# A fused Sobel and log-exp kernel: VectorE's four operations of a chunk in another order, and one row of each GpSimd addition moved to VectorE

### What does this kernel compute?

```python
# layer 0: depthwise 3x3 Sobel magnitude of the normed image
gx = conv(gn(x), kx)                       # kx = [[-1,0,1],[-2,0,2],[-1,0,1]]
gy = conv(gn(x), ky)                       # ky = [[1,2,1],[0,0,0],[-1,-2,-1]]
x = x + sqrt(gx * gx + gy * gy + 1e-8)
# layer 1: channel mix in the log domain
xr = relu(gn(x)) + 0.1
x = x + exp(einsum('bihw,ij->bjhw', log(xr), E)) + bias
```

### What does the change do?

- VectorE's order in step k was box k, root addition k-3, difference k, half sum k-1. It is now box k, root addition k-3, half sum k-1, difference k, and then the fourth row of the row addition of chunk k+2 (`last_row`, 256 elements).
- GpSimd adds three of the four rows of a chunk (768 elements in place of 1,024) from chunk 2 on, and waits for the difference p of chunk k-2 (`p_ready`) where it waited for the box of chunk k-2 (`box_done`).
- ScalarE's order in step k was square p k, square y k-3, square q k, root k-1. It is now square y k-3, root k-1, square p k, square q k.
- TensorE's order is what it was, but for the last chunk of an image, whose second half of the sum VectorE now does.

```diff
--- before.py
+++ after.py
...
@@ -264,10 +266,13 @@
                 nc.gpsimd.memset(t[:], v).then_inc(const_set, 1)
 
             def pair_rows(n, k, u):
-                if not (isinstance(k, int) and k < 2):
-                    pool.wait_ge(box_done, n * CH + k - 1)
-                nc.gpsimd.tensor_tensor(pair_sum[:, u, :, 1:W + 1], rows3(k), rows3(k, ahead=1),
-                                        ALU.add).then_inc(pairs_done, 1)
+                if isinstance(k, int) and k < 2:
+                    nc.gpsimd.tensor_tensor(pair_sum[:, u, :, 1:W + 1], rows3(k), rows3(k, ahead=1),
+                                            ALU.add).then_inc(pairs_done, 1)
+                    return
+                pool.wait_ge(p_ready, n * CH + k - 1)
+                nc.gpsimd.tensor_tensor(pair_sum[:, u, 0:ROWS - 1, 1:W + 1], rows3(k)[:, 0:ROWS - 1],
+                                        rows3(k, ahead=1)[:, 0:ROWS - 1], ALU.add).then_inc(pairs_done, 1)
 
             def finish(n, k, u):
                 pool.wait_ge(exped, n * CH + k + 1)
@@ -359,8 +364,21 @@
                 v.tensor_tensor(top_box[:, 0], top_pair[:, 0, 0:W + 1], top_pair[:, 0, 1:W + 2],
                                 ALU.add).then_inc(top_done, 1)
 
+            def last_row(n, k, u):
+
+                if isinstance(k, int) and k == EARLY - 1:
+                    dve.wait_ge(late_in, n * LATE_IN + LATE_IN)
+                if isinstance(k, int) and k == CH - 1:
+                    dve.wait_ge(padded, n * PADS + PADS)
+                    dve.wait_ge(halo_in, n * 32 + 32)
+                dve.wait_ge(box_done, n * CH + k - 1)
+                v.tensor_tensor(pair_sum[:, u, ROWS - 1:ROWS, 1:W + 1], rows3(k)[:, ROWS - 1:ROWS],
+                                rows3(k, ahead=1)[:, ROWS - 1:ROWS], ALU.add).then_inc(last_row_done, 1)
+
             def boxes(n, k, u):
                 dve.wait_ge(pairs_done, n * CH + k + 1)
+                if not (isinstance(k, int) and k < 2):
+                    dve.wait_ge(last_row_done, n * (CH - 2) + k - 1)
                 if isinstance(k, int) and k < 2:
                     dve.wait_ge(padded, n * PADS + PADS - 1 + k)
                 if not (isinstance(k, int) and k < 2):
@@ -407,23 +425,31 @@
                         top(n)
                     if k == 3:
                         add_root(n, 0, 0)
-                    p_difference(n, k, k % 2)
                     if k > 0:
                         add_squares(n, k - 1, k - 1)
+                    p_difference(n, k, k % 2)
+                    last_row(n, k + 2, k % 2)
 
                 def step(k, j, columns=BANK):
                     boxes(n, k, j % 2)
                     add_root(n, k - 3, (j + 1) % 4)
+                    add_squares(n, k - 1, (j + 3) % 4, columns)
                     p_difference(n, k, j % 2)
-                    add_squares(n, k - 1, (j + 3) % 4, columns)
-
-                with dve.Fori(0, CH // 4 - 2) as t:
+                    if not (isinstance(k, int) and k >= CH - 2):
+                        last_row(n, k + 2, j % 2)
+
+                with dve.Fori(0, (EARLY - 8) // 4) as t:
                     for j in range(4):
                         step(4 * t + 4 + j, j)
                 for j in range(4):
+                    step(EARLY - 4 + j, j)
+                with dve.Fori(EARLY // 4, CH // 4 - 1) as t:
+                    for j in range(4):
+                        step(4 * t + j, j)
+                for j in range(4):
                     step(CH - 4 + j, j, N if j == 3 else BANK)
                 add_root(n, CH - 3, 1)
-                add_squares(n, CH - 1, 3)
+                add_squares(n, CH - 1, 3, N)
                 add_root(n, CH - 2, 2)
                 add_root(n, CH - 1, 3)
 
@@ -545,8 +571,8 @@
 
             def root(n, k, z):
                 act.wait_ge(summed, n * CH + k + 1)
-                if not (isinstance(k, int) and k == CH - 2):
-                    act.wait_ge(pe_summed, n * PE_SUMS + (PE_SUMS if isinstance(k, int) and k == CH - 1 else k + 1))
+                if not (isinstance(k, int) and k >= CH - 2):
+                    act.wait_ge(pe_summed, n * PE_SUMS + k + 1)
                 a.activation(psum[z][:], psum[z][:], ACT.Sqrt, bias=eps_sobel[:, 0:1], scale=sx[:, 3:4]).then_inc(rooted, 1)
 
             def square_y(n, k, z):
@@ -558,24 +584,21 @@
             def phase_a(n, first=False):
                 pad(n, first)
                 for k in range(4):
+                    if k == 1:
+                        act.wait_ge(x_stat, n * X_STATS + X_STATS)
+                    if k == 3:
+                        square_y(n, 0, 0)
+                    if k > 0:
+                        root(n, k - 1, k - 1)
                     square_p(n, k, k % 2)
                     square_q(n, k, k)
-                    if k == 1:
-                        act.wait_ge(x_stat, n * X_STATS + X_STATS)
-                    if k > 0:
-                        root(n, k - 1, k - 1)
-                square_y(n, 0, 0)
 
                 def step(k, j):
+                    square_y(n, k - 3, (j + 1) % 4)
+                    root(n, k - 1, (j + 3) % 4)
                     if not (isinstance(k, int) and k >= CH - 2):
                         square_p(n, k, j % 2)
-                    square_y(n, k - 3, (j + 1) % 4)
-                    if isinstance(k, int) and k == CH - 1:
-                        root(n, k - 1, (j + 3) % 4)
-                        square_q(n, k, j)
-                    else:
-                        square_q(n, k, j)
-                        root(n, k - 1, (j + 3) % 4)
+                    square_q(n, k, j)
 
                 with act.Fori(0, CH // 4 - 2) as t:
                     for j in range(4):
@@ -655,13 +678,8 @@
             def sum_squares(n, k, z):
 
                 pe.wait_ge(q_squared, n * CH + k + 1)
-                if isinstance(k, int) and k == CH - 1:
-                    pe.wait_ge(pool_squared, n * 2 + 2)
-                for bank in range(1, BN):
-                    columns = slice(bank * BANK, (bank + 1) * BANK)
-                    i = nc.tensor.matmul(psum[z][:, columns], plus[:], p_buf[z % 2][:, columns], start=False, stop=True,
-                                         skip_group_check=True)
-                i.then_inc(pe_summed, 1)
+                nc.tensor.matmul(psum[z][:, BANK:N], plus[:], p_buf[z % 2][:, BANK:N], start=False, stop=True,
+                                 skip_group_check=True).then_inc(pe_summed, 1)
 
             def warm(count, z):
 
@@ -691,14 +709,12 @@
                     sum_squares(n, k - 1, k - 1)
                 with pe.Fori(0, CH // 4 - 2) as t:
                     for j in range(4):
-                        k = 4 * t + 4 + j
-                        q_difference(n, k, j)
-                        sum_squares(n, k - 1, (j + 3) % 4)
+                        q_difference(n, 4 * t + 4 + j, j)
+                        sum_squares(n, 4 * t + 3 + j, (j + 3) % 4)
                 for k in range(CH - 4, CH):
                     q_difference(n, k, k % 4)
                     if k < CH - 1:
                         sum_squares(n, k - 1, (k - 1) % 4)
-                sum_squares(n, CH - 1, 3)
                 pe.wait_ge(y_squared, n * CH + CH - 3)
                 warm(WARM_Y, 0)
                 pe.wait_ge(y_stat, n * Y_STATS + 3)
```

More of the change, by code:

```diff
@@ L124, in build @@
         pairs_done = sem("pairs_done")
+        last_row_done = sem("last_row_done")
+        pe_summed = sem("pe_summed")
         top_done = sem("top_done")
@@ L132, in build @@
         summed = sem("summed")
-        pe_summed = sem("pe_summed")
         rooted = sem("rooted")
@@ L150, in build @@
         LATE_LOADED = LATE // GROUP * 32
-        PE_SUMS = CH - 1
+        PE_SUMS = CH - 2
         X_STATS = 8
@@ L222, in _ @@
                 sp.wait_ge(pairs_done, n * CH + CH)
+                sp.wait_ge(last_row_done, n * (CH - 2) + CH - 2)
                 halos(n + 1)
```

### What does the profiler show before the change?

How to read it: one execution, slowest core, us unless ns; L and a number is a source line. 1 busy time by engine, 2 the same in 40 slices (tenths; PEclk the granted TensorE clock), 3 DMA queues, 4 the chain that set the end, 5 groups by cost and what they waited for, 6 DMA issues and landing times.

```text
span 4625.2 us, 45915 instructions
## 1 busy us (share of the span) xinstructions
PE 3578.7 (77%) x8032; PEld 1475.8 (32%) x8032; DVE 4422.9 (96%) x5200; ACT 3297.7 (71%) x3697; POOL 2377.0 (51%) x1064
## 2 busy tenths in 40 slices
PE   2877878788787887868778787787877878788786
PEld 0333323233232333323333233332323323233232
DVE  5999999999999999999999999999999999999998
ACT  1776767767677676777767677676776767767677
POOL 1455464554646446464553745537455464644646
PEclk9999999999999999999999999999999999999999
DMA  9056091651907429084380824709256191652706
GB/s 203 0 160 195 19 299 36 198 157 45 294 16 226 129 73 282 1 250 103 108 247 10 280 65 139 216 10 290 54 175 180 29 289 36 211 144 60 241 0 145
DMA packets 91882, 649.46 MB, mean 140 GB/s; under 512 B 17248, under 2 KB 19680, under 8 KB 19680
## 3 DMA queue, kind: packets, MB, share of 16 engines
q1 hardware_dynamic: 91872, 649.37, 48.6%
HBM read 270.76 MB, written 268.44 MB: 117 GB/s over the span
## 4 chain that ended last, share of the span: by engine, by line
DVE 42%; issue 36%; PE 8%; DMA 5%; DVEq 4%; ACT 2%; SPq 2%; POOL 0%; ACTq 0%; POOLq 0%
DVE box L369 10%; DVE bn L323 8%; DVE image L458 5%; DVE work L384 5%; DVE work L453 4%; DVE work L387 3%; DMA out<-image 2%; PE psum L640 2%; DMA image<-x 2%; PE psum L669 2%; DVE image L400 2%; DVE work L383 2%; DVE psum L395 2%; PE psum L650 1%; PE psum L662 1%
## 5 line engine op out<-in xcount | busy, mean ns | idle before, releaser
L269 POOL TENSOR_TENSOR pair_sum<-image 128x1024 f32 (+1 forms) x512 | 1218.0, 2379 | 1565.1 <-DVE box L369 1466.6
L640 PE MATMUL psum<-box,plus 128*128 128x512 f32 x2048 | 1119.2, 628 | 426.5 <-ACT psum L555 394.4
L274 POOL TENSOR_TENSOR image<-pair_sum,image 128x832 f32 (+1 forms) x512 | 1098.5, 2145 | 534.7 <-ACT pair_sum L599 533.3
L679 PE MATMUL psum<-work,mix 128*128 128x512 f32 x2048 | 1013.9, 619 | 396.0 <-ACT work L592 396.0
L540 ACT ACTIVATE work<-work 128x1024 f32<-128x1024 f32 x480 | 507.3, 1057 | 675.4 <-DVE work L384 389.4
L592 ACT ACTIVATE work<-work,shift,scale_y 128x1024 f32<-128x1024 f32 x512 | 633.1, 1240 | 303.8 <-DVE work L453 303.5
L650 PE MATMUL psum<-box,minus 128*128 128x512 f32 x1536 | 787.2, 594 | 0.0
L679 PEld LDWEIGHTS psum<-work,mix 128*128 128x128 f32 x2048 | 350.6, 190 | 1059.3 <-issue 1042.5
L369 DVE TENSOR_TENSOR box<-pair_sum 128x1028 f32<-128x1028 f32 x512 | 658.8, 1287 | 28.9 <-PE psum L648 18.2
L640 PEld LDWEIGHTS psum<-box,plus 128*128 128x128 f32 x2048 | 356.5, 192 | 986.0 <-ACT psum L555 734.3
L400 DVE SCALAR_TENSOR_TENSOR image<-psum,bias_sb,image 128x1024 f32 (+1 forms) x512 | 652.0, 1273 | 10.5 <-ACT psum L550 10.5
(11 more groups left out here) (59 smaller groups left out, 2335.1 us busy)
## 6 DMA issues: line engine op xcount, KB each, us to landing
out<-image SPq DMA_DIRECT2D x512, 512.0 KB, 8.0
image<-x SPq DMA_DIRECT2D x270, 512.0 KB, 8.3
late<-x SPq DMA_DIRECT2D x90, 1024.0 KB, 18.0
image<-late SPq DMA_DIRECT2D x90, 1024.0 KB, 10.3
image<-x SPq DMA_DIRECT2D x16, 1024.0 KB, 24.7
box<-x SPq DMA_DIRECT2D x30, 512.0 KB, 5.9
image<-box SPq DMA_DIRECT2D x15, 1024.0 KB, 9.1
image<-x SPq DMA_DIRECT2D x32, 64.0 KB, 2.2
```

The source lines that it names most:

```text
L269: nc.gpsimd.tensor_tensor(pair_sum[:, u, :, 1:W + 1], rows3(k), rows3(k, ahead=1), ALU.add).then_inc(pairs_done, 1)
L274: nc.gpsimd.tensor_tensor(rows(k, REST), exps[u][:, 0:REST], rows(k, REST), ALU.add).then_inc(final, 1)
L640: nc.tensor.matmul(dst, plus[:], box[:, r:r + BROWS, 1:W + 1], start=True, stop=False)
L679: i = nc.tensor.matmul(mix_psum[u][:, b * BANK:(b + 1) * BANK], mix[:], logs[u][:, b * BANK:(b + 1) * BANK], start=True, stop=True)
```

### How long did it take before?

| | before |
|---|---|
| time, median of 3 runs | 4628.84 us (4627.64 to 4634.36) |
| span of the profiled execution | 4625.2 us |
| busy: VectorE (DVE) | 4422.9 us, 96% |
| busy: TensorE (PE) | 3578.7 us, 77% |
| busy: ScalarE (ACT) | 3297.7 us, 71% |
| busy: GpSimd (POOL) | 2377.0 us, 51% |
| mean granted TensorE clock | 0.973 |
| one ScalarE square of p, L540 | 1057 ns (480 of them) |
| one ScalarE square of q, L544 | 1002 ns (512) |
| one ScalarE root, L550 | 1154 ns (512) |
| one GpSimd row addition, L269 | 2379 ns (512) |
| one VectorE difference p, L387 (odd chunks) | 2342 ns (256) |

### Faster or slower?

New time over old: 1.1102, so slower.

The changed kernel takes 5143.01 us (median; 5123.49 to 5147.48, 4 runs) against 4628.72 us before: ratio 1.1102, 95% interval 1.1082 to 1.1123. It is 514 us slower. The profiled execution took 5140.09 us with a span of 5138.2 us and a mean granted TensorE clock of 0.910.

What follows compares the result with a forecast made beforehand. The prediction took VectorE to bound phase A, then a two-step dependence ring of 11.15 us: 5.57 us a step against 5.48, about 0.1 us lost times 30 steps and 16 images, 45 us, giving 4675 us, range 4590 to 4840.

Steps and rivals of the forecast that it cites:

- the direction: Whole kernel: slower than before, chance 0.67; faster 0.2, within 0.2% 0.13.
- the ring: Phase A, square q of chunk k-1 to that of k+1 through VectorE, TensorE and ScalarE: 11.15 us for two steps.
- 5.57 us a step: Phase A: step length set by the dependences between engines, against a mean of 5.48 us before; about 0.1 us lost.
- if GpSimd goes first the box waits: Phase A, behind VectorE's last row: GpSimd's addition holds the box some 1.8 us, time near 5050 us; no chance given.

### Why was the prediction wrong?

The main cause of the loss is ScalarE's new order. It put the root of a chunk ahead of the squares of the next one, and so tied VectorE to TensorE in a ring over two steps: VectorE's half sum, difference, last row and box, TensorE's q and half sum, ScalarE's root, square of p and square of q, and the half sum again. With ScalarE's order alone put back, the kernel took 4607.24 us in place of 5143.01. VectorE's wait for the square of q shows it: 760 us in the changed kernel, 22 us before, 233 us with ScalarE's order put back.

**Right: the direction and the ring.** The prediction added the ring up to 11.15 us for two steps from durations of the kernel before, and expected that the time saved on the difference would return as VectorE's wait for the square of q. Where the TensorE clock was at its full level the two steps took 11.19 us. The difference did become free of GpSimd, 1.21 us in place of 2.58. None of it reached the time.

**Wrong: 5.57 us a step, because TensorE's part was taken at full clock.** The sum used 3.55 us for q and 1.0 us for TensorE's half sum, as the old trace had them, and didn't ask what the ring does to TensorE. Before, TensorE paused about 0.9 us in each step, for the square of y; in the ring it pauses 2.2 to 2.3 us once in two steps, for the box. In 59% of the pairs of steps (114 of 192) a stretch at half clock followed, and as TensorE is a link of the ring, it made the ring longer: such a pair took 12.88 us where no more than one of its boxes was held up by GpSimd. The mean pair was 12.35 us, 1.2 us above the sum, which over 14 pairs and 16 images is some 270 us, held-up boxes included. With the pause filled by two unused matmuls the kernel took 4880.48 us, 263 us less, and the pairs without a held-up box ran in 11.16 us. So the term that was mis-sized is TensorE's stretch of the ring, and with the 30 held-up boxes that came with the half clock it makes the larger half of the miss of 468 us.

**Wrong in kind: "if GpSimd goes first the box waits", told as a risk of all or nothing.** The forecast saw the two start almost together, let the box win in its likeliest case and priced the other case at about 5050 us. Both happen in one run, by place: inside its loops GpSimd mostly came 0.02 us behind the box; in its straight code behind the loops it started 0.08 us after the difference instead of 0.27, and held the box for 1.6 us, at the same chunks in every image. With GpSimd made to wait for the box the kernel took 5030.84 us, 112 us less; part of that is clock, as the time at half clock fell from 925 to 817 us. The time landed near the price of that risk, but for the most part by another way.

**Missing: the code.** The change splits VectorE's loop in two with four steps written out between. The forecast put no price on that. In the kernel before, the written-out steps alone (eight of them, which brought the same 81 instruction packets) cost 72 us (4700.0 us against 4627.52), as a pause of about 6 us before the first box of each image; the changed kernel shows 78 us of the same wait and the same packets.

Of the 514 us, then, 263 went when TensorE's pause was filled: the clock inside the ring and near it, and the held-up boxes that came with it. Of the 251 us that stayed, the ring at full clock, 11.19 against 10.91 us for two steps, gives 0.28 x 14 x 16 = 63 us, and the code 72. The boxes held up at the fixed chunks lengthen VectorE's box line by 97 us (755 us with the pause filled, 659 before). The rest, about 20 us, wasn't taken apart. That ScalarE's old order gives back more, 536 us, is because a step without held-up boxes then falls to 5.02 us, below the 5.46 us of before: 0.44 x 28 x 16 = 197 us of the time saved on the difference come through, and the held-up boxes and the code take most of that again.

### What carries over to other kernels?

When an order is changed on one engine, follow every dependence around until it closes, over more than one step, and add the ring up; then ask, for each engine that is now in the ring, whether its durations still hold when it pauses at other places and for other lengths, above all TensorE's. A TensorE duration read from a trace holds for the clock at which it was read: the old loop ran at full clock from chunk 6 on, and its rows gave no price for half clock in the ring. And writing loop steps out has a price of its own: look at the instruction queue's packets and at the first wait after the loop's end.

### What did the runs show of the hardware that was not expected?

- A pause of 2.2 to 2.3 us once in 11.2 us was followed by half clock again and again (925 us of 5138 in all); two unused matmuls in the pause brought the time at half clock to 420 us. The old loop, with a pause of about 0.9 us in each step, had no half clock from chunk 6 on. Where it met half clock, at chunk 4, it wasn't free there either: up to 7.66 us for a step in place of 5.87.
- GpSimd answered the same semaphore 0.27 us after the end of VectorE's difference inside GpSimd's loops and 0.08 us after it in its straight code. The box starts 0.25 us after the difference, or later, so GpSimd comes first in the straight code, and in the loops only where the box is late: 80 of the 110 held-up boxes stand at straight code, and the 30 others followed half clock.
- A longer VectorE program cost about 6 us for each pass through the image loop: 81 packets of instructions in place of 9, and 4700.0 us in place of 4627.52 with nothing else changed.
